# Graph attention over 8192 nodes: new order of the first blocks, last chunk in halves, bounds checked by a matmul

## The chip, the cores and the metric

One Trainium2 chip, all eight cores, each with its own rows of the adjacency and no traffic between cores. The metric is the device time in microseconds (us) of the slowest core. Engines: PE is TensorE, DVE VectorE, ACT ScalarE, POOL GpSimd, SP SyncE, which here only issues DMAs.

## The reference

```python
def _L0_gnn_ref(relation, context, adj_tensor, W_common, w_left, b_left, w_right, b_right):
    in_fts = context @ W_common.T                    # 8192x512 @ 512x256
    left = in_fts @ w_left + b_left
    right = in_fts @ w_right + b_right
    logits = left[:, None] + right[None, :]          # 8192x8192
    logits = jnp.where(logits >= 0, logits, 0.2 * logits)
    logits = jnp.where(adj_tensor <= 0.0, -jnp.inf, logits)
    coefs = jax.nn.softmax(logits, axis=-1)
    return jax.nn.relu(coefs @ relation)
x = _layernorm(x + _L0_gnn_ref(x, context, adj, W_common, w_left, b_left, w_right, b_right))   # x: 8192x256, f32
```

## The kernel before

Each core owns 1024 rows of the output, G = 8 groups of 128. It streams all 8192 columns in 64 blocks of 128 (JB): four blocks are a chunk (CB = 4, NCH = 16 chunks), two are a piece (PB = 2, NP = 32 pieces). A piece of the transposed adjacency is 128 x 2 x 1024 f32, 1 MB; a chunk of the context 1 MB, a chunk of x 512 KB. SP issues everything in one order: weights, context 0, x 0, piece 0, context 1, piece 1, x 1, then for each chunk its two pieces and the context and x of the next. The rings hold 8 pieces, 5 chunks of context and 4 of x; SP waits for a place (`load_piece` for multiplied blocks, `load_context` for dots, `load_x` for lows and squares).

For each chunk DVE takes the context times the weight vector v_right (`right_dots`, four dots), clips the result to +-5.5 (`clip`), ACT forms two exponentials (`exponentials`), and DVE packs them as pairs of f16 (`pack`, six small operations). ACT turns the 0/1 adjacency into a mask (`keep`, per piece; `keep_block` and `keep_last` per block), sums squares of x (`squares`) and writes the high half of the scaled x (`high`); DVE writes its low half (`low`), and with one operation per block (`words`, L680, max then min of row words, column word and mask) the weights, each an f32 word that holds a pair of f16. PE does three f16 matmuls of 257 columns per block and group: high and low weights times high x (L364, L365), high weights times low x (L368). The 257th column gives the sum of the softmax. Each group has a PSUM bank of its own for the whole kernel.

The row words need the left dots of all eight groups: chunks 0 and 1 of the context give groups 0 to 3 and 4 to 7. So the first four blocks run in halves: `half_words(0, jb)` (L711) for groups 0 to 3 while the left dots of chunk 1 are being made, then `half_words(1, jb)` for 4 to 7. `repeat_rows` (PE, L351) spreads the row values over all partitions, and ACT and DVE copy them from PSUM (`row_words_low`, `row_words_high`). 8 matmuls of warm-up stand ahead of `repeat_rows(0)` and 8 behind it.

At the end blocks 60 and 61 run for the first six groups (TAIL = 6), then each group finishes its open blocks: groups 0 to 5 have blocks 62 and 63 left, groups 6 and 7 all four. Behind them DVE works in batches of groups (0,1), (2,3), (4,5), (6), (7): `reciprocal`, `residual`, `moments`, `shift`; ACT makes `quotient` and `normalise`; POOL the roots. ACT's order is written out: quotients 0 to 5, normalise 0 and 1, quotient 6, normalise 2 and 3, quotient 7, normalise 4 to 6. DVE does the last row operation itself (L824), and SP stores the groups.

The fast formula holds only within bounds (|right| up to 5.5, square sums from 64 to 1024). DVE checks them in `bounds_by_row` (behind batch 2) and `bounds` (behind batch 3): reductions over rows, a transpose in 32 x 32 blocks, four copies of quadrants, another reduction and transpose, three comparisons. The flag chooses a general path, which these inputs don't need.

Of the kernel before, what the change touches and what calls it, by code (L numbers as in the profile page):

```python
# [10 lines left out]
ALU = mybir.AluOpType  # L11
ACT = mybir.ActivationFunctionType
AX = mybir.AxisListType
# [3 lines left out]
CB = 4  # L17
# [21 lines left out]
def build(nc, x, adj, ctx_in, w_common, w_small, out):  # L39
# [18 lines left out]
    TAIL = 6  # L58
# [16 lines left out]
    with stack:  # L75
# [41 lines left out]
        statT = sb("bounds_transposed", [P, 32])  # L117
        stat4 = sb("bounds_by_quadrant", [32, 32])
        statA = sb("bounds", [32, 32])
        statB = sb("bounds_in_a_row", [32, 32])  # L120
# [11 lines left out]
        flag = seen[0:1, 7:8].bitcast(I32)  # L132

# [40 lines left out]
        s_adjl = [sem(f"last_adjacency_in{k}") for k in range(PB)]  # L174
        s_half = sem("first_words_of_first_groups_ready")
        s_word = sem("words_ready")
# [17 lines left out]
        s_chk = sem("bound_check_steps")  # L194
        s_flag = sem("flag_ready")
# [28 lines left out]
        def _(sp):  # L224
# [77 lines left out]
        def _(pool):  # L302
# [6 lines left out]
            nc.gpsimd.memset(statA[:, :], 0.0).then_inc(s_const, 1)  # L309
# [11 lines left out]
            pool.wait_ge(s_const, 6)  # L321
# [9 lines left out]
        def _(pe):  # L331
# [38 lines left out]
            def x_low_ready(jb):  # L370
                pe.wait_ge(s_flo, jb // CB + 1)
# [25 lines left out]
            for pair in range(CB // 2):  # L397
                for jb in (2 * pair, 2 * pair + 1):
                    x_high_ready(jb)
                    pe.wait_ge(s_half, jb + 1)  # L400
                    high_half(jb, range(GB))
                    if jb == CB - 2:
                        repeat_rows(1)
                for jb in (2 * pair, 2 * pair + 1):
                    low_half(jb, range(GB))
            pe.wait_ge(s_arow, 4)
            for jb in range(CB):
                pe.wait_ge(s_word, jb + 1)
                block(jb, range(GB, G)).then_inc(s_mm, 1)
            for jb in range(CB, JB - CB):  # L410
# [52 lines left out]
        def _(act):  # L463
# [5 lines left out]
            def exponentials(c):  # L469
                act.wait_ge(s_rc, c + 1)  # L470
                cols = slice(c * CB, (c + 1) * CB)
# [7 lines left out]
            def keep_block(jb):  # L479
                act.wait_ge(s_adj[jb // PB], 16)  # L480
                nc.scalar.activation(piece(jb), piece(jb), ACT.Relu, scale=KEEP).then_inc(s_keep0, 1)

            def keep_last(jb):
                a, s = divmod(jb, PB)
                if a < NP - 1:
                    act.wait_ge(s_adj[a % NAB], 16 * (a // NAB + 1))
                else:
                    act.wait_ge(s_adjl[s], 16)
# [8 lines left out]
            def high(c):  # L497
                act.wait_ge(s_fs, c + 1)
                if c >= NXH:
                    act.wait_ge(s_mm, CB * (c - NXH + 1))  # L500
                for s in range(CB):
                    jb = c * CB + s
# [3 lines left out]
            def squares(c):  # L506
                x_in(c)
                for h in range(2):
# [41 lines left out]

# [443 lines left out]
```

## Time and profile before

| | us |
|---|---|
| median of 3 runs | 209.31 (208.91 to 229.64) |
| the profiled execution | 210.47 |
| its span, slowest core (7) | 208.2 |
| spans of cores 0 to 6 | 207.2, 207.0, 206.6, 206.5, 206.1, 206.0, 205.9 |
| PE busy | 183.1 (88%) |
| DVE busy | 174.5 (84%) |
| ACT busy | 122.0 (59%) |
| DMA: 60.62 MB | mean 291 GB/s over the span |

The span is counted from the first to the last instruction of a core; the device time holds some 2 us more. Busy time counts overlapping instructions of an engine once. A row of a timeline gives start, duration, engine, line, operation with out<-in, and in brackets the idle time of the engine before it with what ended it. Successive operations of an engine overlap a little, so the distance of two starts is what one costs.

### The profile page before, as it was taken

The page shows a single profiled execution, that of the slowest core. Times are in us where ns is not written, and L with a number is a line of the kernel's source. Part 1 is how long each engine was busy: PE and PEld are TensorE (multiplying, and loading weights), DVE is VectorE, ACT ScalarE, POOL GpSimd, SP SyncE. Part 2 cuts the span into 40 slices and gives each one's busy share as a digit, 9 for nine tenths or more (in the row PEclk, how much of TensorE's full clock was granted, in tenths as well). Part 3 has the DMA queues.
Part 4 walks back from the last instruction along what each step waited for, and adds up shares of the span by engine and source line. Part 5 has one row for each costly group of instructions (what it writes and reads, how often), then busy time and mean ns, then how long its engine had stood idle before and what let it go on. Part 6 is the DMA issues. An engine that isn't in the chain of part 4 may idle for free.

```text
span 208.2 us, 4283 instructions; the slowest of 8 cores (205.9 to 208.2 us)
## 1 busy us (share of the span) xinstructions
PE 183.1 (88%) x1576; PEld 155.4 (75%) x1576; DVE 174.5 (84%) x468; ACT 122.0 (59%) x219; POOL 6.4 (3%) x22
## 2 busy tenths in 40 slices
PE   0696599999999999999999999999899997999900
PEld 0234378888888888888888888888788786887800
DVE  2089999999999999996979897978899796987791
ACT  2038478293948575739284847464674838473571
POOL 2000000000000000000000000000000000000351
PEclk9999969999999999999999999999999999999975
DMA  4999999999999999999999999999999999910032
GB/s 75 275 351 316 371 309 354 333 346 332 343 342 327 346 338 326 333 317 280 345 327 372 325 338 346 340 339 339 342 340 335 324 312 322 326 48 0 3 128 83
DMA packets 10824, 60.62 MB, mean 291 GB/s; under 512 B 1328, under 2 KB 2352, under 8 KB 4784
## 3 DMA queue, kind: packets, MB, share of 16 engines
q1 hardware_dynamic: 10800, 60.30, 87.3%
q8 instruction: 15, 0.25, 0.5%
q14 instruction: 9, 0.07, 0.1%
HBM read 59.25 MB, written 1.05 MB: 290 GB/s over the span
## 4 chain that ended last, share of the span: by engine, by line
DMA 48%; PE 28%; DVE 17%; issue 2%; ACT 2%; POOLq 0%; SPq 0%; POOL 0%; DVEq 0%
DMA adjacency_words<-in_adj 30%; DMA context_ring<-in_ctx 15%; PE accumulators L364 8%; PE accumulators L365 8%; PE accumulators L368 8%; DVE dot_products L615 5%; DVE adjacency_words L680 4%; PE accumulators L341 3%; DMA w_common_rows<-in_w_common 3%; DVE x_pairs L669 2%; DVE row_statistics L799 1%; DVE rows_out L791 1%; DVE adjacency_words L711 1%; ACT adjacency_words L477 1%; ACT adjacency_words L489 1%
## 5 line engine op out<-in xcount | busy, mean ns | idle before, releaser
L364 PE MATMUL accumulators<-x_pairs,adjacency_words 128*128 128x257 f16 x512 | 117.9, 274 | 6.0 <-DVE adjacency_words L680 2.9
L365 PE MATMUL accumulators<-x_pairs,adjacency_words 128*128 128x257 f16 x512 | 117.9, 274 | 0.0
L680 DVE SCALAR_TENSOR_TENSOR adjacency_words<-row_words,column_words,adjacency_words 128x1024 f32<-128x1024 f32 x60 | 76.7, 1280 | 14.5 <-ACT adjacency_words L477 13.9
L368 PE MATMUL accumulators<-x_pairs,adjacency_words 128*128 128x257 f16 x512 | 70.5, 274 | 0.0
L364 PEld LDWEIGHTS accumulators<-x_pairs,adjacency_words 128*128 128x128 f16 x512 | 50.3, 98 | 14.8 <-issue 5.9
L477 ACT ACTIVATE adjacency_words<-adjacency_words 128x2048 f32<-128x2048 f32 x28 | 53.3, 1902 | 8.2 <-DMA adjacency_words<-in_adj 8.2
L368 PEld LDWEIGHTS accumulators<-x_pairs,adjacency_words 128*128 128x128 f16 x512 | 50.4, 98 | 6.6
L365 PEld LDWEIGHTS accumulators<-x_pairs,adjacency_words 128*128 128x128 f16 x512 | 50.3, 98 | 6.2
L615 DVE SCALAR_TENSOR_TENSOR dot_products<-context_ring,v_right 128x512 f32<-128x512 f32 x64 | 40.5, 685 | 1.0 <-DMA context_ring<-in_ctx 0.7
L513 ACT ACTIVATE squares<-x_ring 128x512 f32<-128x512 f32 x28 | 17.4, 622 | 30.6 <-DMA x_ring<-in_x 30.6
L669 DVE SCALAR_TENSOR_TENSOR x_pairs<-x_ring,x_factors_scaled,x_pairs 128x256 f16<-128x256 f32 x56 | 24.5, 479 | 0.0
L503 ACT ACTIVATE x_pairs<-x_ring,x_factors_scaled 128x256 f16<-128x256 f32 x56 | 23.7, 493 | 0.0
L472 ACT ACTIVATE column_exponentials<-right_clipped 128x4 f32<-128x4 f32 x16 | 3.3, 205 | 16.9 <-DVE right_clipped L635 16.9
L341 PE MATMUL accumulators<-w_common_rows,weight_vectors_repeated 128*128 128x512 f32 x8 | 6.5, 983 | 7.2 <-DMA w_common_rows<-in_w_common 7.2
L615 DVE SCALAR_TENSOR_TENSOR dot_products<-context_ring,accumulators 128x512 f32<-128x512 f32 x8 | 5.0, 681 | 7.5 <-PE accumulators L341 7.5
L341 PEld LDWEIGHTS accumulators<-w_common_rows,weight_vectors_repeated 128*128 128x128 f32 x8 | 2.5, 331 | 10.3 <-DMA w_common_rows<-in_w_common 7.2
L317 POOL TENSOR_SCALAR row_statistics<-row_statistics 128x2 f32<-128x2 f32 (+1 forms) x5 | 1.9, 388 | 197.0 <-DVE row_statistics L802 197.0
L467 ACT ACTIVATE v_right<-accumulators 128x512 f32<-128x512 f32 x1 | 0.6, 597 | 11.5 <-PE accumulators L341 11.5
L518 ACT ACTIVATE rows_out<-accumulators,row_statistics 128x256 f32<-128x256 f32 x8 | 3.5, 469 | 5.6 <-DVE row_statistics L786 5.6
L711 DVE SCALAR_TENSOR_TENSOR adjacency_words<-row_words,column_words,adjacency_words 128x512 f32<-128x512 f32 x8 | 5.7, 747 | 0.4 <-ACT row_words L545 0.4
L513 ACT ACTIVATION_READ_ACCUMULATOR squares<-x_ring 128x1 f32 x28 | 5.2, 186 | 0.0
L615 DVE DVE_READ_ACCUMULATOR dot_products<-context_ring,v_right 128x1 f32 x64 | 5.2, 81 | 0.0
(67 smaller groups left out, 79.6 us busy)
## 6 DMA issues: line engine op xcount, KB each, us to landing
adjacency_words<-in_adj SPq DMA_DIRECT2D x31, 1024.0 KB, 30.4
context_ring<-in_ctx SPq DMA_DIRECT2D x16, 1024.0 KB, 30.6
x_ring<-in_x SPq DMA_DIRECT2D x14, 512.0 KB, 29.7
own_x<-in_x SPq DMA_DIRECT2D x2, 512.0 KB, 14.2
adjacency_words<-in_adj SPq DMA_DIRECT2D x2, 512.0 KB, 29.6
out_rows<-rows_out SPq DMA_DIRECT2D x8, 128.0 KB, 1.8
w_common_rows<-in_w_common SPq DMA_DIRECT2D x1, 512.0 KB, 6.0
eight_vectors_and_biases<-in_w_small SPq DMA_DIRECT2D x1, 3.0 KB, 1.9
```

The lines of the kernel that those rows point to most:

```text
L341: m = nc.tensor.matmul(ps[:, 6 + c, 0:CIN], wrep[:, c, h, :], W[:, h, :], start=(h == 0), stop=(h == HB - 1))
L364: nc.tensor.matmul(ps[:, g, 0:D + 1], hi, X[:, 0, 0:D + 1], start=first, stop=False)
L365: nc.tensor.matmul(ps[:, g, 0:D + 1], lo, X[:, 0, 0:D + 1], start=False, stop=False)
L368: return nc.tensor.matmul(ps[:, g, 0:D + 1], hi, X[:, 1, 0:D + 1], start=False, stop=last)
L477: nc.scalar.activation(slot[a % NAB], slot[a % NAB], ACT.Relu, scale=KEEP).then_inc(s_keep, 1)
L503: nc.scalar.activation(X16[:, c % NXH, s, 0, 0:D], xblock(c, s), ACT.Copy, scale=Fs[:, jb:jb + 1]).then_inc(s_hi, 1)
L513: nc.scalar.activation(sjunk[:, h, :], rows.rearrange("p s d -> p (s d)"), ACT.Square, accum_out=SS[:, n:n + 1]).then_inc(s_sq, 1)
L518: nc.scalar.activation(y[:, g, :], ps[:, g, 0:D], ACT.Relu, scale=st[:, g, 0:1]).then_inc(s_quo, 1)
L615: nc.vector.scalar_tensor_tensor(out=djunk[:, k % 4, :], in0=source, scalar=1.0, in1=v, op0=ALU.mult, op1=ALU.mult, accum_out=target).then ...
L669: nc.vector.scalar_tensor_tensor(out=X16[:, c % NXH, s, 1, 0:D], in0=xblock(c, s), scalar=Fs[:, jb:jb + 1], in1=X16[:, c % NXH, s, 0, 0:D] ...
L680: nc.vector.scalar_tensor_tensor(out=w, in0=arow[:, :], scalar=t[:, jb:jb + 1], in1=w, op0=ALU.max, op1=ALU.min).then_inc(s_word, 1)
L711: nc.vector.scalar_tensor_tensor(out=w, in0=arow[:, cols], scalar=t[:, jb:jb + 1], in1=w, op0=ALU.max, op1=ALU.min).then_inc(s_word if h e ...
```

## The change

The first two blocks alone run in halves. DVE makes all left dots (those of chunk 1 too) ahead of the first half word, ACT makes both copies of the first half of the row words, and DVE one of the second; blocks 2 and 3 get whole words. The first piece is loaded block by block, its second block behind context 1.

The last chunk becomes two units of two blocks each for dots, clip, exponentials, pack and high (`unit_of`, `blocks_of`; clip and pack take a unit's columns). Its context and x are loaded in halves, each half ahead of its piece, and pieces 30 and 31 block by block. On DVE word 59 stands ahead of the dots of the last chunk.

At the end blocks 60 and 61 run for all groups, block 62 for four (STAIR = 4), then groups 0 to 3 finish with block 63 alone, and 4 to 7 with 62 and 63. The bounds are compared in each partition ahead of the first reciprocal, PE sums the outcomes over the partitions with one matmul against ones behind group 3, and DVE compares the three counts behind the first batch; group 7 waits until they are read.

The diff, cut (8 columns of indentation left out; the declarations, the same edits by unit in `clip`, `pack`, `words`, `high` and `squares`, and the waits that only count one memset less are left out):

```diff
...
-    TAIL = 6
+    STAIR = 4
+    LOOSE = 320
...
+def unit_of(jb):
+    return jb // CB if jb < JB - CB else NCH - 1 + (jb - (JB - CB)) // PB
+def blocks_of(u):
+    return range(u * CB, (u + 1) * CB) if u < NCH - 1 else range(JB - CB + (u - NCH + 1) * PB,
+                                                                JB - CB + (u - NCH + 2) * PB)
 def xblock(c, s):
...
     def load_piece(a):
+        if a == 0:
+            sp.dma_start(ring[:, 0, 0, :], adj[0][:, 0, :]).then_inc(s_adj0, 16)
+            load_context(1)
+            sp.dma_start(ring[:, 0, 1, :], adj[0][:, 1, :]).then_inc(s_adj[0], 16)
+            return
...
-        if a == NP - 1:
+        if a >= NP - PPC:
...
-                sp.dma_start(ring[:, a % NAB, s, :], adj[a][:, s, :]).then_inc(s_adjl[s], 16)
+                k = (a - NP + PPC) * PB + s
+                sp.dma_start(ring[:, a % NAB, s, :], adj[a][:, s, :]).then_inc(s_adjl[k], 16)
...
+    def load_last_columns(h):
+        c, two = NCH - 1, slice(h * PB, (h + 1) * PB)
+        sp.wait_ge(s_dot, CB * (c - NCB + 1))
+        sp.dma_start(cring[:, c % NCB, two, :], ctx_in[c][:, two, :]).then_inc(s_ctxl[h], 16)
+        sp.wait_ge(s_lo, CB * (c - NXB + 1))
+        sp.wait_ge(s_sq, 2 * (c - NXB + 1))
+        sp.dma_start(xring[:, (c - OWN) % NXB, two, :], x[c][:, two, :]).then_inc(s_xl[h], 16)
     def store(n):
...
-    load_context(1)
...
+            if c == NCH - 1:
+                load_last_columns(a - c * PPC)
...
-        if c + 1 < NCH:
+        if c + 1 < NCH - 1:
...
     def x_high_ready(jb):
...
-        pe.wait_ge(s_fhi, jb // CB + 1)
+        pe.wait_ge(s_fhi, unit_of(jb) + 1)
...
-    for pair in range(CB // 2):
-        for jb in (2 * pair, 2 * pair + 1):
-            x_high_ready(jb)
-            pe.wait_ge(s_half, jb + 1)
-            high_half(jb, range(GB))
-            if jb == CB - 2:
-                repeat_rows(1)
-        for jb in (2 * pair, 2 * pair + 1):
-            low_half(jb, range(GB))
+    for jb in range(PB):
+        x_high_ready(jb)
+        pe.wait_ge(s_half, jb + 1)
+        high_half(jb, range(GB))
+        if jb == 0:
+            repeat_rows(1)
+    for jb in range(PB):
+        low_half(jb, range(GB))
...
-    for jb in range(CB):
+    for jb in range(PB):
...
-    for jb in range(CB, JB - CB):
+    for jb in range(PB, JB - CB):
...
-    for jb in range(JB - CB, JB - PB):
+    for jb in range(JB - CB, JB - 1):
...
-        block(jb, range(TAIL))
+        block(jb, range(G if jb < JB - PB else STAIR))
...
-        for jb in range(JB - PB if g < TAIL else JB - CB, JB):
+        for jb in range(JB - 1 if g < STAIR else JB - PB, JB):
...
+        if g == STAIR - 1:
+            pe.wait_ge(s_const, 5)
+            pe.wait_ge(s_chk, 5)
+            nc.tensor.matmul(ps[0:1, G - 1, LOOSE:LOOSE + 3], ones[:, 0:1], stat[:, 8:11], start=False, stop=True,
+                             skip_group_check=True).then_inc(s_count, 1)
+        if g == G - 2:
+            pe.wait_ge(s_chk, 7)
...
-        pe.wait_ge(s_const, 6)
+        pe.wait_ge(s_const, 5)
...
+    row_exponentials(0)
...
-    row_exponentials(0)
...
+    row_words_high(0)
+    row_words_low(0)
+    exponentials(0)
+    high(0, (0,))
...
-    exponentials(0)
-    row_words_low(0)
-    high(0)
+    high(0, (1,))
+    row_exponentials(1)
+    high(0, (2, 3))
+    row_words_low(1)
...
-    row_exponentials(1)
-    row_words_low(1)
-    row_words_high(1)
...
-    for c in range(1, NCH):
+    for c in range(1, NCH - 1):
...
-        if c == NCH - 1:
-            keep_last(JB - CB)
-            keep_last(JB - CB + 1)
-        elif c > 1:
+        if c > 1:
...
-        if c == NCH - 1:
-            keep_last(JB - PB)
-            keep_last(JB - PB + 1)
-        else:
-            keep(PPC * c + 1)
+        keep(PPC * c + 1)
+    for h in range(2):
+        squares(NCH - 1, (h,))
+        keep_last(JB - CB + h * PB)
+        exponentials(NCH - 1 + h)
+        keep_last(JB - CB + h * PB + 1)
+        high(NCH - 1 + h)
...
-        dve.wait_ge(s_ctx[c % NCB], 16 * (c // NCB + 1))
+        if c < NCH - 1:
+            dve.wait_ge(s_ctx[c % NCB], 16 * (c // NCB + 1))
+        else:
+            dve.wait_ge(s_ctxl[blocks[0] // PB], 16)
...
-    row_words_high(0)
+    left_dots(1, range(1))
...
+    left_dots(1, range(1, CB))
+    left_terms(1)
...
+    row_words(1)
...
-    left_dots(1)
-    half_words(0, 2)
-    left_terms(1)
-    half_words(0, 3)
-    low(0, (2, 3))
-    row_words(1)
-    right_dots(1, range(CB - 1))
+    row_words_high(1)
...
-    right_dots(1, range(CB - 1, CB))
+    low(0, (2, 3))
+    right_dots(1, range(1))
+    words(2)
+    right_dots(1, range(1, 2))
+    words(3)
+    right_dots(1, range(2, CB))
...
-    half_words(1, 2)
-    half_words(1, 3)
-    for c in range(1, NCH):
+    for c in range(1, NCH - 1):
...
-        if c + 1 < NCH:
+        if c + 1 < NCH - 1:
...
-        words(c * CB + 3)
+            words(c * CB + 3)
+    words(JB - CB - 1)
+    right_dots(NCH - 1, (0, 1))
+    clip(NCH - 1)
+    pack(NCH - 1)
+    words(JB - CB)
+    low(NCH - 1, (0, 1))
+    words(JB - CB + 1)
+    right_dots(NCH - 1, (2, 3))
+    clip(NCH)
+    pack(NCH)
+    words(JB - PB)
+    low(NCH - 1, (2, 3))
+    words(JB - 1)
     def bounds_by_row():
-        dve.wait_ge(s_const, 6)
+        dve.wait_ge(s_const, 5)
...
-        nc.vector.tensor_reduce(stat[:, 0:1], r[:, :], AX.X, ALU.max).then_inc(s_chk, 1)
-        nc.vector.tensor_reduce(stat[:, 1:2], r[:, :], AX.X, ALU.min, negate=True).then_inc(s_chk, 1)
-        nc.vector.tensor_reduce(stat[:, 2:3], SS[:, :], AX.X, ALU.max).then_inc(s_chk, 1)
-        dve.wait_ge(s_chk, 3)
-        nc.vector.transpose(statT[:, :], stat[:, :]).then_inc(s_chk, 1)
-        dve.wait_ge(s_chk, 4)
-        nc.vector.tensor_reduce(stat[:, 8:9], statT[:, :], AX.X, ALU.max).then_inc(s_chk, 1)
+        nc.vector.tensor_reduce(stat[:, 0:1], r[:, :], AX.X, ALU.max, apply_absolute_value=True).then_inc(s_chk, 1)
+        nc.vector.tensor_reduce(stat[:, 1:2], SS[:, :], AX.X, ALU.max).then_inc(s_chk, 1)
+        dve.wait_ge(s_chk, 2)
+        nc.vector.tensor_scalar(stat[:, 8:9], stat[:, 0:1], REACH, None, ALU.is_gt).then_inc(s_chk, 1)
+        nc.vector.tensor_scalar(stat[:, 9:10], stat[:, 1:2], SQ_MOST, None, ALU.is_gt).then_inc(s_chk, 1)
+        nc.vector.tensor_scalar(stat[:, 10:11], stat[:, 1:2], SQ_LEAST, None, ALU.is_ge).then_inc(s_chk, 1)
     def bounds():
-        dve.wait_ge(s_chk, 5)
-        for q in range(4):
-            nc.vector.tensor_copy(stat4[:, q:q + 1], stat[q * 32:(q + 1) * 32, 8:9]).then_inc(s_chk, 1)
-        dve.wait_ge(s_chk, 9)
-        nc.vector.tensor_reduce(statA[:, 0:1], stat4[:, 0:4], AX.X, ALU.max).then_inc(s_chk, 1)
-        dve.wait_ge(s_chk, 10)
-        nc.vector.transpose(statB[:, :], statA[:, :]).then_inc(s_chk, 1)
-        dve.wait_ge(s_chk, 11)
-        nc.vector.tensor_scalar(seen[0:1, 0:2], statB[0:1, 0:2], REACH, None, ALU.is_gt).then_inc(s_chk, 1)
-        nc.vector.tensor_scalar(seen[0:1, 2:3], statB[0:1, 2:3], SQ_MOST, None, ALU.is_gt).then_inc(s_chk, 1)
-        nc.vector.tensor_scalar(seen[0:1, 3:4], statB[0:1, 2:3], SQ_LEAST, None, ALU.is_lt).then_inc(s_chk, 1)
-        dve.wait_ge(s_chk, 14)
-        nc.vector.tensor_reduce(seen[0:1, 7:8], seen[0:1, 0:4], AX.X, ALU.max).then_inc(s_flag, 1)
+        dve.wait_ge(s_count, 1)
+        count = ps[0:1, G - 1, LOOSE:LOOSE + 3]
+        nc.vector.tensor_scalar(seen[0:1, 0:2], count[:, 0:2], 0.0, None, ALU.is_gt).then_inc(s_chk, 1)
+        nc.vector.tensor_scalar(seen[0:1, 2:3], count[:, 2:3], 0.5, None, ALU.is_lt).then_inc(s_chk, 1)
+        dve.wait_ge(s_chk, 7)
+        nc.vector.tensor_reduce(seen[0:1, 7:8], seen[0:1, 0:3], AX.X, ALU.max).then_inc(s_flag, 1)
     def reciprocal(turn, k):
...
     def finish(turn, unscale=None):
+        if turn == 0:
+            bounds_by_row()
...
-            if turn == 0 and k == NB - 3:
-                bounds_by_row()
-            if turn == 0 and k == NB - 2:
+            if turn == 0 and k == 0:
...
```

## Rows read from the trace of the kernel before

**Rows 1.** Stages, core 7: window, busy by engine, granted clock, DMA share, GB/s.
```profile
20.00:30.00 10.00, 7.31 (x54) 5.61 (x53) 9.51 (x28) 5.02 (x11) 0.00 (x0) 0.83 1.02 345
...
140.00:160.00 20.00, 19.14 (x173) 16.52 (x171) 17.99 (x42) 11.57 (x22) 0.00 (x0) 1.00 1.00 339
```

**Rows 2.** Waits of PE, core 7: total us, times, longest.
```profile
PE accumulators L364 <- DVE adjacency_words L680: 2.9, 5, 1.1
```

**Rows 3.** Timeline of PE, last chunks: start, us, engine, line, idle before.
```profile
176.07 0.27 PE L364 MATMUL accumulators<-x_pairs,adjacency_words 128*128 128x257 f16 x1 [1.10 <-DVE adjacency_words L680]
...
191.60 0.27 PE L364 MATMUL accumulators<-x_pairs,adjacency_words 128*128 128x257 f16 x1 [0.52 <-DVE adjacency_words L680]
```

**Rows 4.** Timeline of ACT, the masks of pieces 28 and 30.
```profile
172.62 1.91 ACT L477 ACTIVATE adjacency_words<-adjacency_words 128x2048 f32<-128x2048 f32 x1 [1.51 <-DMA adjacency_words<-in_adj]
...
183.76 2.00 ACT L489 ACTIVATE adjacency_words<-adjacency_words 128x1024 f32<-128x1024 f32 x2 [0.87 <-DMA adjacency_words<-in_adj]
```

**Rows 5.** Timeline of PE on core 0, block 56.
```profile
175.45 0.27 PE L364 MATMUL accumulators<-x_pairs,adjacency_words 128*128 128x257 f16 x1 [0.99 <-DVE adjacency_words L680]
```

**Rows 6.** Timeline of DVE behind the last block.
```profile
192.79 0.17 DVE L786 RECIPROCAL row_statistics<-accumulators 128x2 f32<-128x2 f32 x1 [1.33 <-PE accumulators L368]
...
193.87 0.69 DVE L791 SCALAR_TENSOR_TENSOR rows_out<-rows_out,own_x 128x512 f32<-128x512 f32 x1 [0.91 <-ACT rows_out L518]
...
195.55 0.69 DVE L791 SCALAR_TENSOR_TENSOR rows_out<-rows_out,own_x 128x512 f32<-128x512 f32 x1
...
198.97 0.22 DVE L760 TENSOR_REDUCE bounds_by_partition<-right 128x1 f32<-128x64 f32 x1
...
199.79 0.42 DVE L791 SCALAR_TENSOR_TENSOR rows_out<-rows_out,own_x 128x256 f32<-128x256 f32 x1
...
200.84 0.66 DVE L771 COPY bounds_by_quadrant<-bounds_by_partition 32x1 f32<-32x1 f32 x4
...
202.33 0.40 DVE L791 SCALAR_TENSOR_TENSOR rows_out<-rows_out,own_x 128x256 f32<-128x256 f32 x1
...
204.41 0.41 DVE L824 TENSOR_SCALAR rows_out<-rows_out,row_statistics 128x256 f32<-128x256 f32 x1 [0.96 <-POOL row_statistics L319]
```

**Rows 7.** Timeline of DVE and PE, the first blocks.
```profile
17.63 0.72 DVE L705 CAST row_words<-accumulators 128x512 f16<-128x512 f32 x1
...
18.92 1.41 DVE L711 SCALAR_TENSOR_TENSOR adjacency_words<-row_words,column_words,adjacency_words 128x512 f32<-128x512 f32 x2
...
24.36 0.27 PE L364 MATMUL accumulators<-x_pairs,adjacency_words 128*128 128x257 f16 x1 [1.75 <-DVE adjacency_words L711]
...
27.11 0.42 PE L364 MATMUL accumulators<-x_pairs,adjacency_words 128*128 128x257 f16 x1
...
30.22 0.27 PE L364 MATMUL accumulators<-x_pairs,adjacency_words 128*128 128x257 f16 x1
```

**Rows 8.** Timeline of DVE, the last chunk.
```profile
179.82 0.68 DVE L615 SCALAR_TENSOR_TENSOR dot_products<-context_ring,v_right 128x512 f32<-128x512 f32 x1
...
182.38 0.17 DVE L635 TENSOR_SCALAR right_clipped<-right 128x4 f32<-128x4 f32 x1
...
183.73 0.15 DVE L647 SCALAR_TENSOR_TENSOR x_factors_scaled<-x_factors,x_within_bounds 128x4 f32<-128x4 f32 x1
...
186.19 0.89 DVE L669 SCALAR_TENSOR_TENSOR x_pairs<-x_ring,x_factors_scaled,x_pairs 128x256 f16<-128x256 f32 x2
...
188.98 2.48 DVE L680 SCALAR_TENSOR_TENSOR adjacency_words<-row_words,column_words,adjacency_words 128x1024 f32<-128x1024 f32 x2
```

**Rows 9.** DMA issues: count, KB each, median us from issue to landing.
```profile
adjacency_words<-in_adj SPq DMA_DIRECT2D x31, 1024.0 KB, 30.4
...
out_rows<-rows_out SPq DMA_DIRECT2D x8, 128.0 KB, 1.8
```

**Rows 10.** Timeline of ACT behind the last block.
```profile
199.06 1.09 ACT L522 ACTIVATE rows_out<-rows_out,row_statistics 128x256 f32<-128x256 f32 x2 [0.24 <-DVE row_statistics L807]
...
200.31 0.47 ACT L518 ACTIVATE rows_out<-accumulators,row_statistics 128x256 f32<-128x256 f32 x1 [0.17 <-DVE row_statistics L786]
```

More of the change, by code:

```diff
@@ L173, in build @@
         s_keepl = sem("last_masks_ready")
-        s_adjl = [sem(f"last_adjacency_in{k}") for k in range(PB)]
+        s_adjl = [sem(f"last_adjacency_in{k}") for k in range(CB)]
+        s_ctxl = [sem(f"last_context_in{k}") for k in range(2)]
+        s_xl = [sem(f"last_x_in{k}") for k in range(2)]
         s_half = sem("first_words_of_first_groups_ready")
+        s_adj0 = sem("first_adjacency_block_in")
         s_word = sem("words_ready")
@@ L467, in _, with exponentials @@
             nc.scalar.activation(vr[:, :], ps[:, 7, 0:CIN], ACT.Copy).then_inc(s_vr, 1)
[L469 to L471 removed]
+            def exponentials(u):
+                act.wait_ge(s_rc, u + 1)
+                cols = slice(blocks_of(u)[0], blocks_of(u)[-1] + 1)
                 nc.scalar.activation(E[:, cols], rc[:, cols], ACT.Exp, scale=SLOPE - 1.0).then_inc(s_exp, 1)
@@ L495, in x_in, with high, squares @@
                     act.wait_ge(s_x[(c - OWN) % NXB], 16 * ((c - OWN) // NXB + 1))
[L497 to L502, printed above, removed]
+            def high(u, blocks=None):
+                act.wait_ge(s_fs, u + 1)
+                for jb in blocks or blocks_of(u):
+                    c, s = divmod(jb, CB)
+                    if c >= NXH:
+                        act.wait_ge(s_mm, CB * (c - NXH + 1))
                     nc.scalar.activation(X16[:, c % NXH, s, 0, 0:D], xblock(c, s), ACT.Copy,
                                          scale=Fs[:, jb:jb + 1]).then_inc(s_hi, 1)
-            def squares(c):
-                x_in(c)
-                for h in range(2):
+            def squares(c, halves=(0, 1)):
+                if c < NCH - 1:
+                    x_in(c)
+                for h in halves:
+                    if c == NCH - 1:
+                        act.wait_ge(s_xl[h], 16)
                     n = 2 * c + h
@@ L616, in dot, with left_dots @@
                                                op1=ALU.mult, accum_out=target).then_inc(done, 1)
-            def left_dots(c):
+            def left_dots(c, blocks=range(CB)):
                 dve.wait_ge(s_ctx[c], 16)
-                for s in range(CB):
+                for s in blocks:
                     g = c * CB + s
@@ L630, in right_dots, with clip, pack @@
                     dot(cring[:, c % NCB, s, :], vr[:, :], r[:, jb:jb + 1], s_dot)
[L632 to L634 removed]
+            def clip(u):
+                first, last = blocks_of(u)[0], blocks_of(u)[-1]
+                cols, halves = slice(first, last + 1), slice(first // PB, last // PB + 1)
+                dve.wait_ge(s_dot, last + 1)
                 nc.vector.tensor_scalar(rc[:, cols], r[:, cols], -REACH, REACH, ALU.max, ALU.min).then_inc(s_rc, 1)
[L636 to L646 removed]
+                dve.wait_ge(s_sq, last // PB + 1)
+                nc.vector.tensor_scalar(fit[:, halves], SS[:, halves], SQ_MOST, None, ALU.is_le).then_inc(s_fit, 1)
+            def pack(u):
+                first, last = blocks_of(u)[0], blocks_of(u)[-1]
+                cols, halves, n = slice(first, last + 1), slice(first // PB, last // PB + 1), (last + 1 - first) // PB
+                c = first // CB
+                Xc = X16[:, c % NXH, first % CB:last % CB + 1, :, :]
+                dve.wait_ge(s_exp, 2 * (u + 1))
+                dve.wait_ge(s_fit, u + 1)
                 nc.vector.scalar_tensor_tensor(
[L648 to L650 removed]
+                    out=Fs[:, cols].rearrange("p (h s) -> p h s", h=n), in0=F[:, cols].rearrange("p (h s) -> p h s", h=n),
+                    scalar=FSCALE, in1=fit[:, halves].rearrange("p (h o) -> p h o", o=1).broadcast_to(
+                        [P, n, PB]), op0=ALU.mult, op1=ALU.mult).then_inc(s_fs, 1)
                 nc.vector.tensor_scalar(Et[:, cols].bitcast(I32), E[:, cols].bitcast(I32), HIGH_BITS, None,
```

46 lines of the change are left out of this document (14 added, 32 removed).

## The prediction

> **What bounds the kernel now.** I read the stage table first, then the waits of TensorE, then the two ends of the timeline. In the middle, 140 to 160 us, the DMA engines are 1.00 busy at 339 GB/s and PE is busy for 19.14 of 20 us [rows 1]: transfer and matmuls are nearly matched. Which of them sets the end is seen in the waits. In the loop over the blocks PE waits only for words of VectorE (DVE), 2.9 us in five waits [rows 2]; block 56 starts at 176.07 after 1.10 us of idle [rows 3], and its word hung on piece 28, which ScalarE (ACT) had to wait for until 172.62 [rows 4]. So the stream of transfers sets when block 56 starts. From there PE runs eight blocks of 24 matmuls at 0.11 us, 2.64 us each, with one break: 0.52 us of idle in front of the word of block 63, at 191.60 [rows 3]. Of the 2.9 us, 2.9 - 0.52 = 2.4 us lie before the last chunk: so much later could PE run in the middle without ending later. Core 0 shows the same picture: it waits last at 175.45, and then runs through [rows 5]. Behind PE stands a tail of DVE: from the first reciprocal at 192.79 to the last row operation at 204.41, 11.62 us [rows 6]. Two stretches of it are the check of the bounds: 198.97 to 199.79 and 200.84 to 202.33, together 2.31 us.
>
> **The start.** Before, the first half word is written at 18.92 and PE reaches the upper halves at 30.22; four half blocks at 12 x 0.11 = 1.32 us bring block 4 to 35.5 [rows 7]. After, four left dots at 0.61 us (the dots of a chunk run from 179.82 to the clip at 182.38, four by 0.61 and a gap [rows 8]) stand ahead of the first half word, one of them in the time in which ACT makes the exponentials. ACT now makes both copies of the first row words, of which DVE made one at 17.63, 0.72 us [rows 7], so the exponentials come at about 18.15, 0.5 us later; pack costs 0.6 us as at the end, where it runs from 183.73 to about 184.37 [rows 8]. Pack ends at 19.15, three dots 21.0, the left terms 21.55: the first half word comes 2.6 us later. In return the second half of the row words is ready near 25.5, blocks 2 and 3 take whole words (1.20 us: two in 2.48 less an overlap of 0.08 [rows 8]) and lose four half words. DVE then goes on: half words 0 and 1 of the second half to 26.9, lows 27.7, a dot, word 2 by 29.5, word 3 by 31.3, two dots, clip, pack, word 4 by 34.85. PE: high half of block 0 at 22.3, repeated rows, high half of block 1, lows, upper halves to about 30.0 if the start is at the low clock level, blocks 2 and 3 to 35.3. So block 4 starts between 34.85 (DVE sets it) and 35.3, against 35.5: -0.65 to -0.2 us. I book it at **0**, since the DMA stream hides it: before 149 us an earlier PE only finds piece 28 missing later on. The added DMA of the first piece moves 512 KB of block 1 behind the context of chunk 1; the bytes in front of piece 28 are the same. SP issues it once more, 0.4 to 0.9 us, with transfers queued for 30 us [rows 9].
>
> **The last chunk.** The bytes stay, the order changes: half the context and half of x (0.79 MB, 2.3 us at 339 GB/s) go behind piece 30. What SP waits for here (dots, lows, squares of older chunks) it waited for before as well, and pieces 30 and 31 are queued behind it. Blocks 56 to 59 see nothing of that. On DVE word 59 moves ahead of the dots: word 58 ends at 179.82, word 59 at 181.02, two dots 182.24, clip 182.4, ACT's exponentials 0.4 us with nothing to cover them, pack to 183.45, word 60 to 184.65 (its piece lands 2.3 us before 183.76 [rows 4], the mask takes 1.0), two lows 185.45 (0.89 for two with the overlap, 0.79 without [rows 8]), word 61 186.65, two dots 187.88, clip, exponentials and pack 189.05, word 62 190.25, two lows 191.05, word 63 **192.3**. Before, it was written by 191.46 [rows 8]: the second clip and pack (0.8 us) and two uncovered trips to ACT make it later. But PE now needs it later: blocks 60 and 61 run with all eight groups (5.28 us from 186.63), block 62 with four (1.32), so block 63 is due at 193.23. The cover is 0.93 us. PE runs through, and ends at 176.07 + 8 x 2.64 = 197.2 instead of 197.9. Two groups were summed at 192.75 before; now at 193.23 + 6 x 0.11 + 0.16 = **194.05**. So the tail starts 1.3 us later although PE ends 0.65 earlier.
>
> **The tail.** bounds_by_row (about 0.7 us by its old 0.82 [rows 6], one reduction and the transpose fewer, two small comparisons more) goes from 192.3 to 193.0 while DVE waits for PE: cost 0. The 3-column matmul costs PE 0.11 us, at 194.6. bounds() is now two comparisons and a reduction of one partition, 0.3 us (upper bound 0.5, if reading PSUM is dear). It sits behind the first moments at 196.8, so group 7's matmuls, due at 196.6, wait 0.4 us; they end by 197.75 and are needed by DVE only at 200.9: cost 0. DVE then goes, with the steps of before: residuals at 195.17, 195.17 + 1.68 + 0.3 = 197.2, 198.9, 200.6 [rows 6]. By DVE's work alone the last residual would come 1.05 us later (199.79 to 200.84), at 201.65 instead of 202.33. But ACT stands in the way: it runs two normalisations (1.09 us with the overlap [rows 10]) and then the quotient of group 7 (0.47). Before, they began at 199.06, 0.2 us after the shift, and the quotient had to wait at 200.31 for its reciprocal. Now the shift comes at 200.5, normalisations 200.7 to 201.7, quotient 202.1, residual at 202.17. From there to the last row operation 2.08 us as before: 204.25 against 204.41.
>
> **Sum**, core 7: +1.30 (first two groups later) -2.31 (check) +0.31 (what is left of it) +0.54 (ACT's quotient) = **-0.16 us**, span 208.04. Core 0 had no break before block 63; there the groups come 1.9 us later and the sum is +0.4: 207.2 becomes 207.6, still below. The profiled execution took 210.47 with a span of 208.2; the median of the runs is 209.31. The same difference from the median gives 209.31 - 0.16 = 209.15, so **209.2**. Unknowns: the start from -0.65 to +0.6 (hidden), the word of block 63 from -0.5 to +1.5 against a cover of 0.93, bounds() 0.3 to 0.5, ACT's trip 0.3 to 0.6. By them this case reaches from 208.4 to 210.1.
>
> **Rivals.**
> *The gains stay (208.0).* If ACT is not in the way in the tail, 0.54 us more are saved: 208.65. If PE and not the stream set the end, the start's 0.65 us would come too: 208.0. For it: PE is full from 30 to 149 us. Against: the 1.10 us at 176.07 [rows 3]. 0.20.
> *The start runs at the low clock (210.4).* The granted clock is 0.83 in the stretch 20 to 30 us [rows 1]: at 27.11 matmuls last 0.42 us and start 0.21 apart (1.2 GHz) instead of 0.11 (2.4 GHz), in the burst that began at 24.36 after 1.75 us of idle [rows 7]. After the change PE has nothing to do from 18.5 to 22.3. If all 56 small steps up to the upper halves ran 0.10 us slower, block 4 would start near 38.9, 3.4 us late; 2.4 are hidden, +1.0 on core 7. It decides from 2.4 us on; for 2% it needs 6.6. The Trainium skill, "TensorE: Matmul & The Clock Gate", Part 1, says that an idle array falls to half rate and has to be busy before it is full again; these rows agree. 0.12.
> *Word 63 comes late (210.2).* Every microsecond beyond the cover of 0.93 goes through; two more trips to ACT that are 1 us longer each would give +1.0. 0.10.
> *Smaller transfers are dearer (213).* Four more DMAs. A 128 KB store lands 1.8 us after its issue [rows 9]; were such a fixed time paid in the stream, piece 28 came 1.8 late and the last context 3 x 1.8 more, some 4 us in all. Against it: the chunks of x and the halves of piece 31 are 512 KB already, and behind 30.4 us of queued transfers [rows 9] such a time lies beside others; the engines are 1.00 busy with all of them in the mix [rows 1]. The Trainium skill, "DMA: Bandwidth & Descriptors", Rule under Bandwidth, wants DMAs of 1 MiB and more for 75% of peak; its measured 6.15 us for one alone would make the four halves several microseconds dearer, an estimate; the trace's full queue speaks against it. 0.03.
>
> **Chances.** The forecast 0.55, the rivals 0.20, 0.12, 0.10 and 0.03. The range **207.8 to 210.7** takes in the forecast's own, the first rival and most of the second and third. Faster by over 2% (below 205.1; 2% is about what a measurement of this kernel can tell from no change) would need more than all gains together: 0.03. Slower by over 2% (above 213.5): the last rival or the clock with much more: 0.04. Within: 0.93.
>
> **What would show it.** Right: PE's last wait for a word before the last chunk still near 176 us with piece 28 landing near 172.6; no wait before block 63; first reciprocal near 194.1; check in front of it; ACT's quotient of group 7 as the releaser of the last residual; DVE's last row operation 10.2 us after the first reciprocal. Wrong: no DMA-bound waits left at the end (then the start counts), a granted clock below 1 past 30 us, a wait before block 62 or 63, or the first reciprocal before 193.5.

## The result and the profile after

The changed kernel takes 211.07 us (median of 16 runs, 210.25 to 211.76) against 209.46 before: ratio 1.0074 with a 95% interval of 1.0057 to 1.0092. It is slower by 1.6 us; the forecast was 209.2, the range ended at 210.7. In some executions of any of the kernels, as in the 229.64 us one of the table ahead, some of the cores show a lower granted clock, and the ratios leave these out. The two profiled executions are single ones: that of the kernel before took 210.47 us, 1.0 more than its median, that of the changed kernel 0.8 less than its own. So their traces show where time goes, and differences of a microsecond are taken from the ratios.

The tail went nearly as worked out. DVE, and one row of ACT, on core 1, the slowest one of the profiled execution (210.25 us, span 208.5):

```profile
193.49 0.21 DVE L809 TENSOR_REDUCE bounds_by_partition<-right 128x1 f32<-128x64 f32 x1
...
194.57 0.17 DVE L827 RECIPROCAL row_statistics<-accumulators 128x2 f32<-128x2 f32 x1 [0.47 <-PE accumulators L390]
...
202.04 0.46 ACT L545 ACTIVATE rows_out<-accumulators,row_statistics 128x256 f32<-128x256 f32 x1
...
202.53 0.42 DVE L832 SCALAR_TENSOR_TENSOR rows_out<-rows_out,own_x 128x256 f32<-128x256 f32 x1
...
204.64 0.41 DVE L865 TENSOR_SCALAR rows_out<-rows_out,row_statistics 128x256 f32<-128x256 f32 x1 [0.96 <-POOL row_statistics L341]
```

From the first reciprocal to the last row operation it is 10.07 us, where [rows 6] have 11.62; the check of the bounds stands ahead of it, and ACT is busy with the quotient of group 7 from 202.04 until just before the last residual at 202.53. But the first reciprocal comes between 192.8 and 194.6 on the eight cores (mean 193.8), where before it came between 190.3 and 192.8 (mean 191.2): 2.6 us later in the mean. Worked out were 1.3 us for core 7 and 1.9 for core 0; these two have 1.1 and 1.9, the other six 1.6 to 3.5. PE on core 1 tells why in part: it still waits before block 63, where no wait was forecast.

```profile
175.72 0.27 PE L386 MATMUL accumulators<-x_pairs,adjacency_words 128*128 128x257 f16 x1 [0.22 <-DVE adjacency_words L716]
...
193.72 0.27 PE L386 MATMUL accumulators<-x_pairs,adjacency_words 128*128 128x257 f16 x1 [0.51 <-DVE adjacency_words L716]
```

Six of eight cores have that wait (0.17 to 0.51 us), though block 63 is due later than it was; two of them wait 0.78 and 1.25 us before block 62 as well. (Before, seven cores waited 0.19 to 0.71 us for word 63.) The wait at 175.72 is the last one before the last chunk, as forecast. The words are late because the masks are, and these because the transfers are. ACT on core 1:

```profile
180.35 1.06 ACT L513 ACTIVATE adjacency_words<-adjacency_words 128x1024 f32<-128x1024 f32 x1 [0.53 <-DMA adjacency_words<-in_adj]
...
184.25 1.06 ACT L513 ACTIVATE adjacency_words<-adjacency_words 128x1024 f32<-128x1024 f32 x1 [1.75 <-DMA adjacency_words<-in_adj]
...
187.81 1.06 ACT L513 ACTIVATE adjacency_words<-adjacency_words 128x1024 f32<-128x1024 f32 x1 [0.51 <-DMA adjacency_words<-in_adj]
```

Block 61 lands at 184.25, later than the whole piece 30 did [rows 4], though 0.79 MB fewer lie ahead of it. The stages of core 1 (busy times by engine, then granted clock, DMA share, GB/s; the columns are those of [rows 1]), first of the kernel before, then of the changed one:

```profile
10.00:15.00 5.00, 4.33 (x13) 1.65 (x11) 3.98 (x13) 1.91 (x6) 0.00 (x0) 1.00 1.00 360
15.00:20.00 5.00, 3.09 (x23) 1.88 (x24) 4.86 (x21) 4.37 (x9) 0.00 (x0) 1.00 0.99 311
172.00:174.00 2.00, 2.00 (x20) 1.78 (x19) 0.49 (x2) 2.00 (x3) 0.00 (x0) 1.00 1.04 324
176.00:178.00 2.00, 2.00 (x20) 1.78 (x19) 2.00 (x4) 0.90 (x1) 0.00 (x0) 1.00 0.97 332
186.00:187.00 1.00, 1.00 (x11) 0.89 (x10) 1.00 (x2) 1.00 (x2) 0.00 (x0) 1.00 0.00 0
```

```profile
10.00:15.00 5.00, 5.00 (x13) 1.86 (x12) 3.65 (x13) 1.36 (x5) 0.00 (x0) 1.00 1.01 249
15.00:20.00 5.00, 2.66 (x18) 1.16 (x16) 4.22 (x20) 3.85 (x9) 0.00 (x0) 1.00 0.99 383
172.00:174.00 2.00, 2.00 (x20) 1.75 (x19) 1.08 (x7) 1.74 (x1) 0.00 (x0) 1.00 0.88 203
176.00:178.00 2.00, 2.00 (x20) 1.78 (x19) 2.00 (x4) 1.58 (x1) 0.00 (x0) 1.00 1.00 244
186.00:187.00 1.00, 1.00 (x11) 0.89 (x10) 1.00 (x3) 0.54 (x2) 0.00 (x0) 1.00 0.54 213
```

The DMA engines are as busy as before (last columns: share near 1) and move 203 and 244 GB/s instead of 324 and 332 while the last chunk is read, and 249 instead of 360 while the first piece is. It is so on every core: from 172 to 178 us they move 192 to 226 GB/s (mean 205), before 317 to 336 (mean 326). Of what the first piece loses some is made up at once, 383 instead of 311 GB/s from 15 to 20 us; at 170 us the stream is still 0.2 MB behind (55.34 MB against 55.53, mean of the cores). On core 1 the stream now ends at 187 to 188, not at 184. Both places are those where the change loads halves: `adj[a][:, s, :]` takes 4 KB of every 8 KB of a megabyte that lies in one run.

### The profile page after: what moved, and what is told of

It reads as the page before. It is cut to its first block, busy times and chain, and to the rows that moved or that the text cites. A ratio compares the mean times of both kernels' runs of the same rounds, so it can differ in the third digit from the quotient of the medians.

```text
span 208.5 us, 4285 instructions; the slowest of 8 cores (207.0 to 208.5 us)
## 1 busy us (share of the span) xinstructions
PE 183.7 (88%) x1578; PEld 155.2 (74%) x1578; DVE 174.3 (84%) x467; ACT 123.1 (59%) x221; POOL 6.7 (3%) x21
## 2 busy tenths in 40 slices
DMA packets 11401, 60.63 MB, mean 291 GB/s; under 512 B 1392, under 2 KB 2416, under 8 KB 5744
## 4 chain that ended last, share of the span: by engine, by line
PE 47%; DMA 36%; DVE 9%; ACT 2%; issue 2%; SPq 1%; POOLq 0%; POOL 0%; DVEq 0%; ACTq 0%
DMA adjacency_words<-in_adj 29%; PE accumulators L386 16%; PE accumulators L387 16%; PE accumulators L390 15%; DMA context_ring<-in_ctx 7%; DVE adjacency_words L716 2%; DVE dot_products L643 2%; DVE row_statistics L840 1%; DVE rows_out L832 1%; ACT adjacency_words L505 1%; DVE x_pairs L702 1%; ACT rows_out L545 1%; ACT rows_out L549 1%; SPq L251 0%; PE accumulators L373 0%
## 5 line engine op out<-in xcount | busy, mean ns | idle before, releaser
L716 DVE SCALAR_TENSOR_TENSOR adjacency_words<-row_words,column_words,adjacency_words 128x1024 f32<-128x1024 f32 x62 | 79.2, 1280 | 13.5 <-ACT adjacency_words L505 13.2
L500 ACT ACTIVATE column_exponentials<-right_clipped 128x4 f32<-128x4 f32 (+1 forms) x17 | 3.5, 206 | 22.5 <-DVE right_clipped L667 22.4
L513 ACT ACTIVATE adjacency_words<-adjacency_words 128x1024 f32<-128x1024 f32 x4 | 4.2, 1056 | 2.8 <-DMA adjacency_words<-in_adj 2.8
```

What stands on the lines that cost most here:

```text
L716: nc.vector.scalar_tensor_tensor(out=w, in0=arow[:, :], scalar=t[:, jb:jb + 1], in1=w, op0=ALU.max, op1=ALU.min).then_inc(s_word, 1)
```

## The experiments

The theory from here on, A: halves that read every second 4 KB (2 KB for x) of HBM are slow, the stream is late by them, and the stream sets the end. Its rivals: B, it is the size of the packets; C, PE's late start or the compute in halves costs the time. The kernel before was timed beside every run on its own chip, and the ratios are to that. Their brackets are 95% intervals. The runs are spread over three chips; the diffs are shortened.

**The last chunk's halves made contiguous.** Only the layout in HBM differs; the packets stay 4 KB and 2 KB.

```diff
-sp.dma_start(ring[:, a % NAB, s, :], adj[a][:, s, :]).then_inc(s_adjl[k], 16)
+sp.dma_start(ring[:, a % NAB, s, :], run_of(adj[a], s, PB)).then_inc(s_adjl[k], 16)   # context and x alike
+m[name][i] = halves_apart(m[name][i])   # inputs: half 0 of a tile, then half 1
```

> The changed kernel, but the halves of the last chunk (context, x, pieces 30 and 31) lie one behind the other in HBM, so that each half is one contiguous run of 512 or 256 KB with the same 4 KB and 2 KB packets. In the changed kernel's profile the DMA engines move 203, 183, 244 GB/s in the stretches 172 to 178 us at a share near 1 (before: 324, 352, 332), and the masks of blocks 61 and 62 wait for their transfers until 184.25 and 187.8. Theory A (reading every second 4 KB of HBM is what is slow): the last chunk streams at about 330 GB/s, the stream ends near 183, no mask of the last chunk waits beyond 183, PE's waits before blocks 62 and 63 go, and the time falls from 211.1 by 0.5 to 1.0 us to about 210.3. Theory B (packets of 4 KB and 2 KB are what is slow): no change of rate, 211.1 within 0.3.

Measured 1.0042 (1.0018 to 1.0066), 211.2 against 210.17, which is 0.3% less than the change's 1.0074, give or take 0.3%. The rate is back: the page's row over 40 slices of 5.2 us, first of the changed kernel, then of this one, from which the last chunk's slices are the 34th to 36th.

```profile
GB/s 74 291 251 398 332 318 333 335 346 329 315 367 310 353 328 351 337 343 332 327 332 355 325 325 314 344 347 352 328 333 348 340 318 200 254 228 7 3 98 114
```

```profile
GB/s 86 296 209 395 326 337 320 347 318 338 327 354 318 338 342 342 327 355 302 344 338 349 323 351 321 348 337 345 344 316 346 334 319 324 292 43 0 3 127 84
```

200, 254, 228 became 324, 292, 43 with the same packets (11401 in both profiles, of the same size classes), and no core waits before block 62 or 63. From 172 to 178 us the eight cores move 326 to 348 GB/s. B falls for the rate. The third slice still shows the first piece's dip, 209 (in the kernel before 351).

**The last chunk loaded whole again**, its compute left in halves.

```diff
-load_last_columns(a - c * PPC)   # a half ahead of each piece
+load_last_columns()              # context and x whole, ahead of pieces 30 and 31; piece 30 whole
```

> The changed kernel with the transfers of the last chunk as before (context and x whole and ahead of pieces 30 and 31, piece 30 whole, piece 31 in two), while dots, packs, masks and words stay in halves. Theory A and B alike: the rate stays near 330 GB/s to the end of the stream at 183, and the time falls to about 210.3. If instead the last chunk's compute in halves (two more trips to ACT on DVE) is what makes word 63 late, the time stays at 211.1, and word 63 is written 2.3 us or more after it was before, with no wait of a mask for its transfer.

1.0114 (1.0076 to 1.0151): a miss, slower than either value expected. The rate stays up (327 GB/s from 172 to 178 us, mean of the cores), but block 60's mask can only start when all of piece 30 is there, and behind it now stand two dots, a clip, a pack and two trips to ACT. ACT on core 1 waits 3.11 us for the piece, and then 2.14 us for the second clip:

```profile
184.09 1.06 ACT L515 ACTIVATE adjacency_words<-adjacency_words 128x1024 f32<-128x1024 f32 x1 [3.11 <-DMA adjacency_words<-in_adj]
...
190.78 0.20 ACT L502 ACTIVATE column_exponentials<-right_clipped 128x2 f32<-128x2 f32 x1 [2.14 <-DVE right_clipped L669]
```

The compute in halves needs the transfers in halves; with whole transfers it costs 0.7% more than with contiguous halves, give or take 0.4%.

**The start alone** on the kernel before.

> The kernel before with only the start of the change: both left dots first, halves of words for two blocks, the first piece by blocks. Theory A (the stream of transfers sets when block 56 starts, the start is hidden): 209.4 within 0.3. Rival (PE starts 2.5 to 3 us later and does not make it up before the end): the late start goes through in part, 210.0 to 210.8.

1.0104 (1.0071 to 1.0138): not hidden, and a miss. Its stream has 4.92 MB by 20 us (GB/s of the stages times their length, mean of the cores), the kernel before 5.17, and the kernel with the old start on the same chip (the check alone, below) 5.19. Three kernels took it apart.

```diff
 # whole piece, old order of its DMAs:
+load_piece(0); load_context(1)
 # or split, but contiguous:
+sp.dma_start(ring[:, 0, 0, :], run_of(adj[0], 0, PB)).then_inc(s_adj0, 16)
 # or the kernel before with nothing but the split:
+sp.dma_start(ring[:, 0, 0, :], adj[0][:, 0, :]).then_inc(s_adj0, 16)
+sp.dma_start(ring[:, 0, 1, :], adj[0][:, 1, :]).then_inc(s_adj[0], 16)
```

> The kernel before with the new order of the first blocks, but the first piece loaded whole and ahead of context 1 as before. The start with its split piece measured 1.0104; its stream had brought 4.92 MB by 20 us against 5.17 before, and 55.1 against 55.5 MB by 170 us, 1.1 us of transfer late. Theory A (the split piece makes the stream late, and the stream sets the end): 5.17 MB by 20 us again, and the ratio falls to 1.000 to 1.005. Theory C (PE's late start is what costs): still 1.010.

> The same start with the first piece split and its second block behind context 1, but each block of it one contiguous run of 512 KB in HBM. If reading every second 4 KB is the slow part, the stream has 5.1 to 5.2 MB by 20 us and the ratio is that of the whole piece, 1.000 to 1.005. If the packets of 4 KB are it, 4.9 MB and 1.010.

> The kernel before with nothing changed but that the first piece is loaded as two DMAs, one per block, every second 4 KB of the 1 MB, in the old order. Theory A: 4.9 MB by 20 us, everything behind 0.8 to 1.1 us late, ratio 1.004 to 1.005. Theory C: 1.000.

Measured 1.0053 (1.0033 to 1.0073), 1.0051 (1.0030 to 1.0073) and 1.0014 (0.9994 to 1.0034), with 5.18, 5.17 and 5.08 MB by 20 us. So the split with every second 4 KB costs the start 0.5% (0.1 to 0.9%), and contiguous it costs nothing that can be seen. In the old order, where the two halves follow each other, the theory expected 4.9 MB and 1.004 to 1.005 and missed: the loss is 0.09 MB, and the time is that of the kernel before within the interval. With the context between them it is 0.27 MB on the chip of the start alone. The kernel before agrees: it reads the two halves of piece 31 one behind the other, every second 4 KB, and moves 314 GB/s from 174 to 182 us (mean of the cores), as much as the kernel with all halves contiguous further down. So what is lost hangs on what stands between the two halves of a tile. In the last chunk of the change x and a whole piece stand between the halves of the context, and nothing between those of a piece; which of its transfers pay, no run separates, and why the order matters stays open.

What then is the other 0.5%? Not PE: **24 idle matmuls in front of block 4** of the kernel before.

```diff
+for _ in range(24):
+    nc.tensor.matmul(ps[:, G - 1, LOOSE:BANK], warm[:, 0:P], warm[:, LOOSE:BANK], start=False, stop=True, ...)
```

> The kernel before with 24 matmuls of 192 columns more on PE in front of block 4, into unused columns of a bank: 24 x 0.08 to 0.11 = 1.9 to 2.6 us of PE, nothing else. It tests the cover of 2.4 us that the prediction gave to a late PE in the middle. Theory A (the stream alone sets the end): ratio 1.000 to 1.002. Theory C (a late PE start goes through in part, since PE is full for 110 us and each core's waits are few): 0.3 to 0.6 of it goes through, ratio 1.003 to 1.007.

0.9994 (0.9976 to 1.0013). The matmuls are there (the row below), and the matmuls with the low halves of x of block 4 start at 37.8 us (mean of the cores), 1.9 us behind the 35.9 of a kernel with the same start on that chip (new check and new order of the groups, below). Nothing of it is seen at the end, to within 0.2%.

```profile
L412 PE MATMUL accumulators<-warm_up 128*128 128x192 f16 x24 | 2.1, 246 | 0.0
```

The exit fits it. From the last row operation to the end of the span the kernels take 3.8 to 4.2 us (mean of the cores: before 3.9, changed 4.0), but the three with the new start and the old check 5.0, 5.1 and 5.1. That is some 1.2 us more than before, where 0.5% is 1.0 us. SP waits longer for its last stores there: with the whole piece 2.0 to 2.9 us on the eight cores, in the kernel before 1.2 to 1.6. SP's wait on core 0 of the start with the whole piece:

```profile
SPq L278 <- DMA out_rows<-rows_out: 2.9, 1, 2.9
```

So I ran **the new start, whole piece, with the new check**.

> The kernel before with the new check and the new start, first piece whole. The start alone (whole piece) measured 1.0053, but its cores' spans end 5.15 us behind the last row operation where every kernel without the pair new start and old check has 3.8 to 4.2; the last row operation itself is no later. Theory D (the start costs nothing, the 1.2 us lie in the exit of that program): with the new check the exit is 4.0 us again, and the ratio is that of the check alone, 0.994 to 0.995. If the new start costs 0.5% in itself: 0.999 to 1.000.

0.9945 (0.9930 to 0.9961), exit 4.1 us, and SP waits 1.1 to 1.9 us; on core 0

```profile
SPq L276 <- DMA out_rows<-rows_out: 1.1, 1, 1.1
```

With the check alone it is 0.9944 (below), so the start's order costs nothing, within 0.3%, though the first matmul of block 4 starts at 35.8 us here and at 34.2 in a kernel with the old start on that chip (means of the cores). Why three programs leave some 1.2 us later stays open.

**The parts of the end**, each on the kernel before.

> The kernel before with only the new check of the bounds (compared per partition ahead of the first reciprocal, one matmul against ones behind group 3, read behind the first batch), and the old order of the last groups. From the changed kernel's tail, 10.06 us from the first reciprocal to the last row operation against 11.61 before on every core: with the first reciprocal where it was, the time falls by 1.55 us to 207.9. If the new check costs PE or DVE time of its own ahead of the first reciprocal, less: 208.5 or more.

0.9944 (0.9923 to 0.9965): the check alone is worth 1.2 us (0.7 to 1.6), where 1.55 was expected. Core 0 of it:

```profile
191.04 0.17 DVE L782 RECIPROCAL row_statistics<-accumulators 128x2 f32<-128x2 f32 x1 [0.80 <-PE accumulators L365]
...
201.12 0.41 DVE L820 TENSOR_SCALAR rows_out<-rows_out,row_statistics 128x256 f32<-128x256 f32 x1 [0.97 <-POOL row_statistics L316]
```

10.08 us from the first reciprocal to the last row operation, as in the changed kernel. With the new order of the last groups added:

```diff
-block(jb, range(TAIL))                                     # blocks 60, 61: six groups
+block(jb, range(G if jb < JB - PB else STAIR))             # blocks 60, 61: eight, 62: four
```

> The kernel before with the new check (0.9944 alone) and the new order of the last groups (blocks 60 and 61 for all eight, block 62 for four, then block 63), nothing else. The first reciprocal needs groups 0 and 1: 1.98 us of matmuls more lie ahead of it, less the wait before block 63 of 0 to 0.7. The tail behind it is fixed by DVE and ACT at 10.06 us, so 1.3 to 2.0 us are added: ratio 1.001 to 1.004. If the end of PE set the time, 0.5 us less than with the check alone: 0.992.

1.0026 (0.9999 to 1.0052): the order costs 0.8% (0.5 to 1.2%), about what the check gave or more. With the last chunk in contiguous halves instead (old start, old order of groups):

> The kernel before with the new check and the last chunk in two units with contiguous halves, old start and old order of the groups. If the second clip, pack and the two trips to ACT only make word 63 later by 0.8 us, the first reciprocal is later by as much: ratio 0.998. If the earlier words of blocks 60 and 61 let PE go on where it waited, 0.992 to 0.994.

0.9995 (0.9975 to 1.0016), 0.5% worse than the check alone, give or take 0.3%; the expected 0.998 lies within the interval. Word 63 is written 1.3 us later than in the kernel with the new order of the groups on that chip (means of the cores 190.8 and 189.4), and all eight cores wait 1.32 us for word 63; core 0:

```profile
190.87 0.27 PE L387 MATMUL accumulators<-x_pairs,adjacency_words 128*128 128x257 f16 x1 [1.32 <-DVE adjacency_words L716]
```

So neither the order nor the halves gain by themselves: the order lets PE's results come late, the halves bring word 63 late under a schedule that wants it early. Together they cost less than one by one: all of them with the new start, contiguous, are the 1.0006 below, and no core of it waits before block 62 or 63, since block 63 is then due later.

**The change with all halves contiguous, with only the first piece's, and as it is.**

> The changed kernel with all its halves contiguous in HBM, those of the first piece and those of the last chunk. With the last chunk alone contiguous the ratio was 1.0042. Theory A: 0.8 to 1.1 us less, ratio 0.998 to 1.001, and 5.1 MB by 20 us. Theory C: no change, 1.004.

> The changed kernel with only the halves of the first piece contiguous in HBM; the last chunk reads every second 4 KB or 2 KB as in the change. With the change beside it on the same chip: Theory A gives this kernel 0.7 us less than the changed one (as 1.0006 against 1.0042 with the last chunk contiguous), ratio near 1.004, and 5.17 MB by 20 us. If only the last chunk's transfers matter, no difference.

> The changed kernel once more, beside its variant with a contiguous first piece. Expected 1.0074 as measured; with the kernel of all halves contiguous at 1.0006 and this one, the price of the strided halves is 0.7% or 1.4 us.

| | last chunk strided | last chunk contiguous |
|---|---|---|
| first piece strided | 1.0066 (1.0050 to 1.0082), first timing 1.0074 | 1.0042 (1.0018 to 1.0066) |
| first piece contiguous | 1.0033 (1.0011 to 1.0054) | 1.0006 (0.9988 to 1.0025) |

Both steps together are worth 0.6% (0.35 to 0.85%), 1.3 us. The first piece's part is 0.33 or 0.36%, the last chunk's 0.24 to 0.32%; a single one of these differences has an interval of some 0.3% to either side, so the sum is clear and the shares are rough. By 20 us the stream has 5.00 and 5.02 MB in the two profiles of the change, 5.18 and 5.20 MB with a contiguous first piece.

**A try at a faster one**: the kernel before, the new check, and block 62 of groups 0 and 1 ahead of block 63 of both.

```diff
+x_high_ready(JB - PB); pe.wait_ge(s_word, JB - PB + 1); block(JB - PB, range(2))
-for jb in range(JB - PB if g < TAIL else JB - CB, JB):
+for jb in range(JB - 1 if g < 2 else JB - PB if g < TAIL else JB - CB, JB):
```

> The kernel before with the new check and block 62 of groups 0 and 1 run ahead of block 63 of both, so that the wait for word 63 holds 0.33 us of work more. The first reciprocal comes 0.33 us earlier where PE waits for word 63 (six of eight cores before), never later: ratio 0.993 against 0.9944 with the check alone. It is also the try at a version faster than both.

207.73 us, 0.9923 (0.9894 to 0.9951), against 209.27: faster than both kernels. That it is better than the check alone (0.9944) is within the intervals.

## Why the prediction was wrong

- **The step that failed** is the one that priced the transfers: of the last chunk "The bytes stay, the order changes", and for the first piece "the bytes in front of piece 28 are the same". The bytes were the same and their rate was not: the halves were priced at the 339 GB/s of [rows 1], and while they were read the cores moved 192 to 226 GB/s, with contiguous halves 317 to 348. This is 0.6%, or 1.3 of the 1.6 us by which the changed kernel is slower, and it alone takes the time out of the range, which ended at 210.7.
- The rival of dearer small transfers had the direction but the wrong cause, and 0.03. It argued with a fixed time for each DMA, and dismissed it for the full queue; contiguous halves of the same size run at full rate, so neither the fixed time nor the size is it. The Trainium skill, "DMA: Bandwidth & Descriptors", Latency and other measured facts, has copies whose rows lie at a pitch of 4 MiB move at 103 GB/s, and at 214 with the pitch padded by 4 KiB. The runs here show a loss of a third (205 against 326 GB/s) at a pitch of 8 KB for rows of 4 KB.
- What is left without it is 1.0006 (0.9988 to 1.0025): the sum's -0.16 us, 0.9992, lies in it, so the other terms are not refuted as a sum. The tail's 10.2 us (194.05 to 204.25) was measured as 10.06 to 10.08. The check's worth, 1.46 us net of ACT in the sum (2.31 - 0.31 - 0.54), was measured as 1.2 (0.7 to 1.6). The later groups, +1.3 on core 7 and +1.9 on core 0, were measured as 0.8% or 1.7 us (1.0 to 2.4). These intervals are wide beside a sum of -0.16, so that it comes out so near is partly luck.
- The cover of 0.93 us before block 63 was enough for the compute in halves (contiguous, no core waits there), and too small for the late landings on top: word 63 was written 1.5 to 3.8 us later than before (mean of the cores 2.7; core 7, for which 0.84 was worked out, 1.5). The compute in halves alone, with contiguous transfers, made it 1.3 us later, so the slow transfers are only a part of that 2.7.
- The stream as the bound held, and so did the cover of a late PE: 1.9 us more cost nothing (0.9994, 0.9976 to 1.0013). The gain at the start did not come: after the change block 4 began at 35.9 us (mean of the cores), before at 35.1; on core 7 at 36.4, where 34.85 to 35.3 was worked out. The low clock did come: in the stretch 20 to 30 us six cores have a granted clock of 0.66, the others 0.69 and 0.83, and before it was 0.73 to 1.00. It was hidden as the rival said it would be below 2.4 us.
- The rivals of kept gains and of a late start fell. The rival of a late word 63 named the place rightly and its cause only in part: the halves of compute alone stay under the cover, and the late transfers carry word 63 over it.

## What to carry to other kernels

Where a full stream of transfers sets the end, a transfer is priced by its rate and not only its bytes: before a tile is loaded in parts, look whether each part is one run of memory, and lay the parts out so if not; two strided halves read one behind the other lost little here, with other transfers between them they cost 0.6% of the time. A first block some 2 us later costs nothing there, and a check moved off the tail's chain is worth a good half of what it took (2.31 us taken, 1.55 off the tail, 1.2 off the time). When the last stage is bound by the engine behind the matmuls, let the first groups finish early rather than all of them together.

## What the runs showed of the hardware

- Reads of every second 4 KB (2 KB for x) of a contiguous megabyte, from all eight cores, in the last chunk of the change: 192 to 226 GB/s for each core from 172 to 178 us, at a DMA share of 0.94 in the mean; the same packets out of contiguous halves 317 to 348. While the first piece is read, from 10 to 15 us, 221 to 265 GB/s, and 321 to 347 with all halves contiguous.
- Two such halves one behind the other lost 0.09 MB of 5.17 by 20 us; with another transfer between them, 0.17 to 0.27 MB.
- Three programs had exits of 5.0 to 5.1 us where all others have 3.8 to 4.2 (means of the cores), with no change in the code of the stores; the cause is open.
